# Two-token-tile groups of a layer norm, recurrence and routing kernel: all 24 products of a group in one piece, the next transposes behind them, and the score copy behind both normalise halves

## The chip, the cores and the metric

The kernel runs on one core of one Trainium2 chip. The metric is the device time of one execution, in microseconds (us), as the median of several runs. The engines are named as in the profile: PE is TensorE's matmul, PEld its weight load, DVE is VectorE, ACT is ScalarE, POOL is GpSimd, SP is SyncE, which only issues DMAs.

## The reference

```python
xn = layernorm(x)                                   # x: 4 x 2048 x 512, float32
# recurrence along the sequence, then a projection
h_t = h_(t-1) * A + xn_t                            # A: 512 decay factors
s = einsum('sbd,do->bso', hs, BC)                   # BC: 512 x 512
# top-1 routing over 8 experts
chosen = argmax(einsum('bsh,eh->bse', xn, gate_w))
ffn = xn + expert_w[chosen] @ xn                    # expert_w: 8 x 512 x 512
out = x + s * silu(ffn)
```

## The kernel before

The 8192 tokens are cut into 32 groups of 256, each of two halves of 128 tokens. The kernel has two stages. The first one goes over the groups: layer norm, recurrence, projection, routing, and for each token a row of normalised data in DRAM and a slot in a table sorted by expert. The second one takes 71 tiles of 128 tokens, sorted by expert, and multiplies each with its expert's matrix. The change lies in the first stage alone.

Every engine has its own instruction stream, written out by hand, and the streams are tied by semaphores. No planner moves anything: on each engine the steps run in the order of the text. With c for the group that PE multiplies, one pass does the following.

PE, in `group(it, c)`: `turn_x(c+1)` transposes the normalised x of group c+1, eight transposes, four for each half of the tokens, and each four wait for their half in `xn_ready`. `product_hi(c)` is two runs of eight 512-column products with the high part of the recurrent state, `product_lo(c)` two runs of four with the low part: 24 in all. `score_parts(c+1)` is the gate product of group c+1, four narrow products at once in different columns of the array. `scores(c+1)` transposes the result back, after ACT has copied it to SBUF (`part_copied`). `ranks(c)` counts tokens by expert. The order is turn, 16 high products, partial scores, 8 low products, scores, ranks. Groups 0 and 1 have an order of their own, and the last three are written out singly.

ACT, in `group(it, c)`: `block_high(c-1)` and `copy_tail(c+1)`; then `copy_head(c+1)`, which waits until DVE has scanned the first half of the columns; `take_s(c-1)`, a copy of two statistics and the two evictions of the products of group c-1; `high_part(c+1)`; `normalise(c+2, 0)` (whose first half also waits until the raw x of that group has been stored to DRAM), `copy_parts(c+1)`, the score copy, `normalise(c+2, 1)` and `root(c+3)`.

DVE, in `group(it, c)`: `scan(c+1)`, four recurrences, one for each 128 columns; `block_low(c-1)`; `statistics(c+3)` and `variance(c+3)`; `turn_w(c)`; `route(c+1)`, which holds the small steps of the standard deviation of group c+3, waits for `scores(c+1)` (`score_done`), and begins with `place(c, 0)`, which waits for `ranks(c)`.

POOL makes the low part of the state (`low_part`), the table's entries and their scatter. SP loops over `next_x(c)` (waits for `turn_x(c)`, then loads x of group c+4), `store_x(c+3)`, `load_w(c+2)` and `store_s(c)` (waits for the evictions of group c).

Of the kernel before, what the change touches and what calls it, by code (L numbers as in the profile page):

```python
# [35 lines left out]
def bass_recurrent_routed(nc, x_in, a_in, bc_in, gate_in, expert_in, out):  # L36
# [5 lines left out]
    TPG = 2  # L42
# [21 lines left out]
    TAIL = GROUPS - 3  # L64
# [17 lines left out]
    with ExitStack() as ctx:  # L82
        def sb(name, shape, dt):
            return ctx.enter_context(nc.sbuf_tensor(name, shape, dt))
# [93 lines left out]
        first = sb("first", [P, TPG], F32)  # L178
# [114 lines left out]
        def rounds(U, it, c, ring):  # L293
            return (U // ring) * it + c // ring


        def wait(engine, semaphore, count):
            if not (isinstance(count, int) and count <= 0):
                engine.wait_ge(semaphore, count)
# [251 lines left out]
        def _(act):  # L551
            def root(it, c):

                act.wait_ge(var_ready, 4 * it + c + 1)
                wait(act, shift_ready, 4 * it + c)
                nc.scalar.activation(std2[:, :], mv[:, c % 4, :, 1], ACT.Sqrt, bias=eps_col[:, 0:1],
                                     scale=4.0).then_inc(std_ready, 1)

            def normalise(it, c, t):

                if t == 0:
                    wait(act, x_stored[c % XR], 16 * (rounds(4, it, c, XR) - (1 if c % XR < XR - 1 else 0) + 1))
                    act.wait_ge(shift_ready, 4 * it + c + 1)
                xt = x_sb[:, c % XR, t]
                nc.scalar.activation(xt, xt, ACT.Identity, bias=shift[:, c % 2, t:t + 1],  # L565
                                     scale=mv[:, c % 4, t, 1:2]).then_inc(xn_ready, 1)
# [11 lines left out]
            def copy_parts(it, c):  # L578
                act.wait_ge(part_done, 4 * it + c + 1)
                wait(act, score_done, 4 * it + c)  # L580
                nc.scalar.copy(score_sb[:, :], part_ps).then_inc(part_copied, 1)

            def high_part(it, c):
                act.wait_ge(scan_done, CH * (4 * it + c + 1))
                wait(act, s_done, TPG * (4 * it + c - 1))
                nc.scalar.copy(hs_hi[c % 2], hs[:, c % 2]).then_inc(hi_done, 1)  # L586

            def block_high(it, c):
                act.wait_ge(wt_done, 4 * it + c + 1)
                nc.scalar.copy(block_of(w_hi, it, c), w_turned).then_inc(w_hi_done, 1)  # L590
# [36 lines left out]
            def group(it, c, start=False):  # L627
                if not start:
                    block_high(0, c - 1)
                copy_tail(it, c + 1)  # L630
                copy_head(it, c + 1)
                if not start:
                    take_s(it, c - 1)
                if start:
                    copy_parts(0, 1)
                high_part(it, c + 1)
                normalise(it, c + 2, 0)
                if not start:
                    copy_parts(it, c + 1)
                normalise(it, c + 2, 1)  # L640
                root(it, c + 3)

            for c in range(TAIL):
                group(0, c, start=(c == 0))
# [322 lines left out]
        def _(pe):  # L967
            pe.wait_ge(const_ready, 17)

            def turn_x(it, c):  # L970
                wait(pe, scan_done, CH * (4 * it + c))
                wait(pe, xnt_head, 4 * it + c)
                for t in range(TPG):
                    pe.wait_ge(xn_ready, TPG * (4 * it + c) + t + 1)
                    for k in range(CH):
                        last = nc.tensor.transpose(xt_ps[:, k, t * P:(t + 1) * P],
                                                   x_sb[:, c % XR, t, k * P:(k + 1) * P], ident[:, :])
                last.then_inc(xt_done, 1)

            def score_parts(it, c, placed=False):  # L980

                pe.wait_ge(xnt_tail, 4 * it + c + 1)
                pe.wait_ge(xnt_head, 4 * it + c + 1)
                wait(pe, slot_ready, 4 * it + c - (0 if placed else 1))
                wait(pe, onehot_ready, 4 * it + c)
                for k in range(CH):
                    last = nc.tensor.matmul(part_ps[k * COLS:(k + 1) * COLS], gate_col[:, k], xnt[:, k],
                                            start=True, stop=True)
                last.then_inc(part_done, 1)

            def scores(it, c):

                pe.wait_ge(part_copied, 4 * it + c + 1)
                for t in range(TPG):
                    last = nc.tensor.transpose(turned_ps[:, t, 0:USED], score_sb[0:USED, t * P:(t + 1) * P],
                                               ident[0:USED, 0:USED])
                last.then_inc(score_done, 1)

            def ranks(it, c, counted=False):

                pe.wait_ge(onehot_ready, 4 * it + c + 1)
                wait(pe, seen_ready, 4 * it + c)
                wait(pe, slot_ready, 4 * it + c)
                nc.tensor.matmul(rank_ps, ones[:, :], e_base[:, :, :], start=True, stop=False)
                for i in range(TPG):
                    nc.tensor.matmul(rank_ps, ones[:, :], seen[:, c % 2, i].unsqueeze(1).to_broadcast([P, TPG, E]),
                                     start=False, stop=False)
                for t in range(1, TPG):
                    for i in range(t):
                        nc.tensor.matmul(rank_ps[:, t], ones[:, :], onehot[:, c % 2, i], start=False, stop=False)  # L1010
                last = nc.tensor.matmul(rank_ps, before[:, :], onehot[:, c % 2], start=False, stop=True)
                if counted:
                    for i in range(TPG):
                        nc.tensor.matmul(count_ps, ones[:, :], seen[:, c % 2, i], start=(i == 0), stop=False)
                    for i in range(TPG):
                        last = nc.tensor.matmul(count_ps, ones[:, :], onehot[:, c % 2, i], start=False,
                                                stop=(i == TPG - 1))
                last.then_inc(rank_done, 1)

            def product_hi(it, c, t, first=False, part=range(CH)):  # L1020
                v = c % 2
                if t == 0:
                    pe.wait_ge(hi_done, 4 * it + c + 1)
                    wait(pe, s_taken, TPG * (4 * it + c - 1))
                for k in part:
                    if first and t == 0 and k % SIDE == 0:
                        pe.wait_ge(bc_lo_done, k // SIDE + 1)
                    left = hs_hi[v][:, k, t * P:(t + 1) * P]
                    nc.tensor.matmul(ps_s[:, 2 * v + t], left, bc_hi[:, k], start=(k == 0), stop=False)  # L1029
                    nc.tensor.matmul(ps_s[:, 2 * v + t], left, bc_lo[:, k], start=False, stop=False)  # L1030

            def product_lo(it, c, t):
                v = c % 2
                pe.wait_ge(lo_done, 4 * it + c + 1)
                for k in range(CH):
                    last = nc.tensor.matmul(ps_s[:, 2 * v + t], hs_lo[v][:, k, t * P:(t + 1) * P], bc_hi[:, k],  # L1036
                                            start=False, stop=(k == CH - 1))
                last.then_inc(s_done, 1)
# [15 lines left out]
            score_parts(0, 0)  # L1054
            scores(0, 0)

            def group(it, c, first=False):
                if first:
                    product_hi(it, c, 0, first=(c == 0))
                    turn_x(it, c + 1)  # L1060
                    product_hi(it, c, 1)
                    product_lo(it, c, 0)
                    score_parts(it, c + 1)
                else:
                    turn_x(it, c + 1)
                    product_hi(it, c, 0)
                    product_hi(it, c, 1)
                    score_parts(it, c + 1)
                    product_lo(it, c, 0)
                product_lo(it, c, 1)  # L1070
                scores(it, c + 1)
                ranks(it, c)

            for c in range(4):
                group(0, c, first=(c < 2))
            with pe.Fori(1, GROUPS // 4 - 1) as it:
                for c in range(4):
                    group(it, c)
            group(0, TAIL - 1)
            a, b, c = TAIL, TAIL + 1, TAIL + 2  # L1080
            turn_x(0, b)
            product_hi(0, a, 0)
# [100 lines left out]
```

## Time and profile before

| what | value |
|---|---|
| median of 3 runs | 511.56 us (510.81 to 511.59) |
| the profiled execution, its own time | 511.46 us |
| its span, first to last instruction | 509.7 us |
| PE busy | 490.1 us, 96% of the span |
| DVE busy | 409.7 us, 80% |
| ACT busy | 260.1 us, 51% |
| POOL busy | 323.2 us, 63% |

Busy time is the union of the instructions of an engine. Matmuls overlap in the pipeline, so a PE that is busy all the time can still be fed late or early. A group of the first stage is best read from one start of a step on PE to the next start of the same step. Line numbers in the rows are those of the kernel above. Several instructions of one line that follow each other stand in one row with their count.

### The profile page before, as it was taken

To read this page: it belongs to the slowest core of one execution; us is meant where nothing else is said; L and a number is where in the kernel's file an instruction comes from. 1 tells how busy PE (TensorE), PEld (TensorE's weight loads), DVE (VectorE), ACT (ScalarE), POOL (GpSimd) and SP (SyncE) were. 2 spreads that over 40 slices of the span, in tenths; PEclk is the share of its full clock that TensorE was granted. 3 is DMA by queue.
4 is the path that set the end of the run, shared out by engine and by line. 5 is a ranking of instruction groups with operands and counts; after the bars stand their busy time and mean duration, and the time that the engine had idled before them with its cause. 6 is when DMAs were issued, how large, how long until landed. Compare 5 with 4: busy or idle time off the path is not lost. (4 is left out here: it accounts for less than half of the span.)

```text
span 509.7 us, 10779 instructions
## 1 busy us (share of the span) xinstructions
PE 490.1 (96%) x2722; PEld 383.3 (75%) x2723; DVE 409.7 (80%) x1077; ACT 260.1 (51%) x500; POOL 323.2 (63%) x390
## 2 busy tenths in 40 slices
PE   7989999999999999999988999999999999999993
PEld 6667777777777777777766888888888888887782
DVE  5989999999899899999854887777777777767672
ACT  4676876776776776786532333333333333332330
POOL 2567667667667766777544667676666666666652
PEclk9999999999999999999999999999999999999998
DMA  7979678778778878776346677777777776767620
GB/s 235 351 254 278 216 259 265 223 252 257 233 245 254 246 235 250 245 240 207 109 136 250 218 246 225 228 238 260 237 229 229 227 238 216 234 186 232 212 84 9
DMA packets 65523, 114.53 MB, mean 225 GB/s; under 512 B 9914, under 2 KB 27962, under 8 KB 65488
## 3 DMA queue, kind: packets, MB, share of 16 engines
q1 hardware_dynamic: 47328, 62.46, 39.2%
q0 software_dynamic: 18160, 51.72, 31.9%
q14 instruction: 26, 0.21, 0.1%
q8 instruction: 9, 0.15, 0.1%
HBM read 66.21 MB, written 55.08 MB: 238 GB/s over the span
## 5 line engine op out<-in xcount | busy, mean ns | idle before, releaser
L1134 PE MATMUL ps_s<-w_hi,split 128*128 x284 | 118.4, 417 | 0.7 <-DVE split L929 0.4
L679 ACT ACTIVATE ps_s<-ps_s 128x512 f32<-128x512 f32 x71 | 41.3, 582 | 149.2 <-PE ps_s L1136 149.2
L526 POOL DMA_INDIRECT out_dram<-work x71 | 73.8, 1039 | 65.7 <-DVE work L942 54.1
L1135 PE MATMUL ps_s<-w_lo,split 128*128 x284 | 112.3, 396 | 0.0
L1136 PE MATMUL ps_s<-w_hi,split 128*128 x284 | 112.3, 395 | 0.0
L1029 PE MATMUL ps_s<-bc_hi,split 128*128 128x512 f32 x256 | 104.4, 408 | 0.7 <-ACT split L586 0.6
L424 POOL TENSOR_TENSOR split<-work,split 128x1024 fp32r<-128x1024 f32 x30 | 72.7, 2423 | 45.6 <-ACT split L586 45.6
L1030 PE MATMUL ps_s<-bc_lo,split 128*128 128x512 f32 x256 | 101.3, 396 | 0.0
L508 POOL DMA_INDIRECT work<-token_rows,work x70 | 74.9, 1070 | 28.4 <-issue 27.4
L442 POOL DMA_INDIRECT slot_table<-token_id,slot_id x64 | 63.5, 992 | 28.6 <-issue 24.5
L724 DVE TENSOR_TENSOR_SCAN work<-a_col,work,ps_xt 128x256 f32<-128x256 f32 x112 | 74.4, 722 | 0.0
L922 DVE TENSOR_SCALAR work<-work 128x512 f32<-128x512 f32 x70 | 38.7, 553 | 37.7 <-DMA work<-token_rows,work 36.8
L1036 PE MATMUL ps_s<-bc_hi,split 128*128 128x512 f32 x256 | 68.5, 408 | 0.0
L929 DVE TENSOR_TENSOR split<-ps_xt,split 128x512 fp32r<-128x512 f32 x71 | 48.9, 688 | 19.9 <-ACT split L674 19.6
L1136 PEld LDWEIGHTS ps_s<-w_hi,split 128*128 128x128 f32 x284 | 53.4, 188 | 12.6
L1134 PEld LDWEIGHTS ps_s<-w_hi,split 128*128 128x128 f32 x284 | 53.7, 189 | 12.0 <-issue 2.4
L1036 PEld LDWEIGHTS ps_s<-bc_hi,split 128*128 128x128 f32 x256 | 45.6, 188 | 21.1 <-issue 11.9
L1135 PEld LDWEIGHTS ps_s<-w_lo,split 128*128 128x128 f32 x284 | 53.6, 189 | 9.7
L1029 PEld LDWEIGHTS ps_s<-bc_hi,split 128*128 128x128 f32 x256 | 48.2, 188 | 11.8 <-issue 0.9
L1030 PEld LDWEIGHTS ps_s<-bc_lo,split 128*128 128x128 f32 x256 | 48.3, 189 | 9.9
L565 ACT ACTIVATE work<-work,shift,mv 128x512 f32<-128x512 f32 x64 | 52.9, 833 | 2.2 <-DMA token_rows<-work 1.2
L942 DVE TENSOR_TENSOR work<-work 128x512 f32<-128x512 f32 x71 | 49.2, 693 | 2.4
(125 smaller groups left out, 730.9 us busy)
## 6 DMA issues: line engine op xcount, KB each, us to landing
token_rows<-work SPq DMA_DIRECT2D x31, 528.0 KB, 3.2
work<-in_L_attn_inputs_dram SPq DMA_DIRECT2D x31, 512.0 KB, 4.8
token_rows<-work SPq DMA_DIRECT2D x29, 512.0 KB, 5.5
work<-in_L_ffn_expert_w_dram SPq DMA_DIRECT2D x128, 64.0 KB, 4.0
slot_table<-w_lo SPq DMA_DIRECT2D x1, 2080.0 KB, 13.5
token_rows<-in_L_attn_inputs_dram SPq DMA_DIRECT2D x3, 512.0 KB, 10.9
out_dram<-work POOLq DMA_INDIRECT x71, 3.3
work<-token_rows,work POOLq DMA_INDIRECT x70, 4.5
```

Of the source, the lines that this page charges most:

```text
L424: nc.gpsimd.tensor_tensor(hs_lo[c % 2], hs[:, c % 2], hs_hi[c % 2], ALU.subtract).then_inc(lo_done, 1)
L442: nc.gpsimd.indirect_dma_start(out=table_flat, out_offset=bass.IndirectOffsetOnAxis(ap=slot_id[:, u, t:t + 1], axis=0), in_=token_id[:, c ...
L508: nc.gpsimd.indirect_dma_start(out=row_sb[:, u], out_offset=None, in_=rows, in_offset=bass.IndirectOffsetOnAxis(ap=tok, axis=0), bounds_ch ...
L526: nc.gpsimd.indirect_dma_start(out=out_flat, out_offset=bass.IndirectOffsetOnAxis(ap=slot_tok[:, n:n + 1], axis=0), in_=o_sb[:, u], in_off ...
L565: nc.scalar.activation(xt, xt, ACT.Identity, bias=shift[:, c % 2, t:t + 1], scale=mv[:, c % 4, t, 1:2]).then_inc(xn_ready, 1)
L724: nc.vector.tensor_tensor_scan(hs[:, v, k, :], a_col[:, k:k + 1].to_broadcast([P, GT]), xt_ps[:, k, :], start, ALU.mult, ALU.add).then_inc ...
L1029: nc.tensor.matmul(ps_s[:, 2 * v + t], left, bc_hi[:, k], start=(k == 0), stop=False)
L1030: nc.tensor.matmul(ps_s[:, 2 * v + t], left, bc_lo[:, k], start=False, stop=False)
L1036: last = nc.tensor.matmul(ps_s[:, 2 * v + t], hs_lo[v][:, k, t * P:(t + 1) * P], bc_hi[:, k], start=False, stop=(k == CH - 1))
L1134: nc.tensor.matmul(z_ps[v], hi, wh, start=(k == 0), stop=False)
L1135: nc.tensor.matmul(z_ps[v], hi, wl, start=False, stop=False)
L1136: last = nc.tensor.matmul(z_ps[v], lo, wh, start=False, stop=(k == CH - 1))
```

## The change

In groups 4 to 27 PE runs all 24 products of the group, then the partial scores of the next group, then the transposes of the x two groups on, then the score transposes and the ranks. Since the transposes run a group earlier, those of group 5 are issued once ahead of the loop, and group 28 leaves its own out. On ACT the score copy of these groups stands behind both halves of normalise instead of between them. No instruction is added to or taken from any engine's work.

```diff
@@ ScalarE, group(it, c, start) @@
+                together = 4 <= c < TAIL - 1
                 high_part(it, c + 1)
                 normalise(it, c + 2, 0)
-                if not start:
+                if not start and not together:
                     copy_parts(it, c + 1)
                 normalise(it, c + 2, 1)
+                if together:
+                    copy_parts(it, c + 1)
                 root(it, c + 3)
@@ TensorE @@
-            def group(it, c, first=False):
+            def group(it, c, first=False, turned=False):
...
                 else:
-                    turn_x(it, c + 1)
+                    if not turned:
+                        turn_x(it, c + 1)
                     product_hi(it, c, 0)
                     product_hi(it, c, 1)
                     score_parts(it, c + 1)
...
+            def group_together(it, c):
+                for t in range(TPG):
+                    product_hi(it, c, t)
+                for t in range(TPG):
+                    product_lo(it, c, t)
+                score_parts(it, c + 1)
+                turn_x(it, c + 2)
+                scores(it, c + 1)
+                ranks(it, c)
+
             for c in range(4):
                 group(0, c, first=(c < 2))
+            turn_x(0, 5)
             with pe.Fori(1, GROUPS // 4 - 1) as it:
                 for c in range(4):
-                    group(it, c)
-            group(0, TAIL - 1)
+                    group_together(it, c)
+            group(0, TAIL - 1, turned=True)
```

## Rows read from the trace of the kernel before

**Rows 1.** Busy time by stretch: us, then PE, PEld, DVE, ACT, POOL; clock.

```profile
40.00:232.00 192.00, 192.00 (x1187) 146.12 (x1185) 175.77 (x614) 138.99 (x277) 134.30 (x180) 1.00 0.80 247
```

**Rows 2.** Waits, 40 to 232 us: total us, times, longest.

```profile
ACT xnt L576 <- DVE work L724: 38.1, 25, 1.8
...
DVE half L734 <- ACT std L556: 11.6, 25, 0.6
```

**Rows 3.** Timeline of PE: the scores of two groups 24 apart.

```profile
46.44 0.34 PE L995 MATMUL ps_gate<-ident,score_sb 104*128 104x104 f32 x2
...
228.72 0.34 PE L995 MATMUL ps_gate<-ident,score_sb 104*128 104x104 f32 x2
```

**Rows 4.** Timeline of one group, PE alone: start us, duration us.

```profile
130.07 0.34 PE L995 MATMUL ps_gate<-ident,score_sb 104*128 104x104 f32 x2
...
130.38 1.07 PE L976 MATMUL ps_xt<-ident,work 128*128 128x128 f32 x8
...
131.21 0.48 PE L1029 MATMUL ps_s<-bc_hi,split 128*128 128x512 f32 x1
...
131.52 0.39 PE L1030 MATMUL ps_s<-bc_lo,split 128*128 128x512 f32 x1
...
134.78 0.40 PE L1030 MATMUL ps_s<-bc_lo,split 128*128 128x512 f32 x1
...
135.11 0.64 PE L987 MATMUL ps_gate<-xnt,gate_col 128*32 128x256 f32 x8
...
135.68 2.13 PE L1036 MATMUL ps_s<-bc_hi,split 128*128 128x512 f32 x8
...
137.64 0.34 PE L995 MATMUL ps_gate<-ident,score_sb 104*128 104x104 f32 x2
```

**Rows 5.** Timeline from one group's scores to the next score copy.

```profile
122.48 0.34 PE L995 MATMUL ps_gate<-ident,score_sb 104*128 104x104 f32 x2
...
122.60 0.30 ACT L556 ACTIVATE std<-mv,eps_col 128x2 f32<-128x2 f32 x1
...
122.76 0.17 PE L1011 MATMUL ps_gate<-onehot,before 128*128 128x16 bf16 x1
...
123.04 0.18 DVE L757 TENSOR_TENSOR placed<-ps_gate,onehot 128x16 f32<-128x16 f32 x1
...
124.60 2.65 DVE L724 TENSOR_TENSOR_SCAN work<-a_col,work,ps_xt 128x256 f32<-128x256 f32 x4
...
126.01 0.59 ACT L576 COPY xnt<-ps_xt 128x512 f32<-128x512 f32 x1 [1.53 <-DVE work L724]
...
127.54 1.07 ACT L586 CAST split<-work 128x1024 fp32r<-128x1024 f32 x1
...
128.49 0.83 ACT L565 ACTIVATE work<-work,shift,mv 128x512 f32<-128x512 f32 x1
...
129.21 0.38 ACT L581 COPY score_sb<-ps_gate 128x256 f32<-128x256 f32 x1
...
129.46 0.84 ACT L565 ACTIVATE work<-work,shift,mv 128x512 f32<-128x512 f32 x1
```

**Rows 6.** Timeline of ACT and PE where a score copy came late.

```profile
30.10 0.81 ACT L565 ACTIVATE work<-work,shift,mv 128x512 f32<-128x512 f32 x1 [0.56 <-DMA token_rows<-work]
30.82 0.35 ACT L581 COPY score_sb<-ps_gate 128x256 f32<-128x256 f32 x1
...
31.22 0.40 PE L995 MATMUL ps_gate<-ident,score_sb 104*128 104x104 f32 x2 [1.53 <-ACT score_sb L581]
```

**Rows 7.** Timeline of PE near the end of the stage: transposes, then scores.

```profile
241.62 1.09 PE L976 MATMUL ps_xt<-ident,work 128*128 128x128 f32 x8
242.55 0.34 PE L995 MATMUL ps_gate<-ident,score_sb 104*128 104x104 f32 x2
```

**Rows 8.** Timeline, group at a sequence's start: the scan, then copy_head.

```profile
132.20 2.41 DVE L724 TENSOR_TENSOR_SCAN work<-a_col,ps_xt 128x256 f32<-128x256 f32 x4
...
133.48 0.59 ACT L576 COPY xnt<-ps_xt 128x512 f32<-128x512 f32 x1 [1.41 <-DVE work L724]
```

**Rows 9.** Timeline of ACT: both normalise halves of the last group.

```profile
238.97 1.52 ACT L565 ACTIVATE work<-work,shift,mv 128x512 f32<-128x512 f32 x2 [0.64 <-DMA token_rows<-work]
```

## The prediction

> **What bounds the kernel now.** I first took the table of busy time by stretch, since the change touches only groups 4 to 27. There PE is busy for 192.00 of 192.00 us, at the full granted clock of 2.4 GHz (1.00), while DVE and ACT have room [rows 1]. Next I read the list of waits of the same stretch. PE is not in it. ACT waits 25 times for DVE's scan, 38.1 us in all, and DVE 25 times for ACT's root, 11.6 us [rows 2]. So PE sets the pace, and the other engines wait with slack. The scores of the group before this stretch of 24 and those of its last one start at 46.44 and 228.72 us: 182.28 us for 24 groups, 7.595 us each [rows 3].
>
> Then I read the timeline of one group on PE, from scores to scores [rows 4]: scores and ranks take 0.31 us (130.07 to 130.38), the eight transposes 0.83, the sixteen high products 3.90, the partial scores 0.57, the eight low products 1.96. Together that is 7.57, so there is no gap.
>
> The last view is the timeline of all engines from one group's scores on [rows 5], since a wait is about to be moved. It shows a loop through three engines that PE's own work hides today. The scores start at 122.48. DVE's first step that needs them and the ranks starts at 123.04, 0.56 later. Its routing steps lead to the scan at 124.60, 1.56 later. When half of the scan is done, ACT's copy_head starts at 126.01 (1.41). ACT then works without a gap through copy_head, the statistics and two evictions to high_part at 127.54 (1.53), to the first normalise at 128.49 (0.95) and to the score copy at 129.21 (0.72). That copy ends 0.38 later, and PE starts 0.05 after such a copy's end: 30.82 + 0.35 = 31.17 and 31.22 in the one place where PE was seen to wait for it [rows 6]. The sum is 7.16 us: the next scores could start 0.43 us before PE gets to them. That is the slack on which the change draws.
>
> **The change, part by part.** *Products in one piece, on PE.* A run of products starts with one long step, 131.21 to 131.52 (0.31), then 14 steps from 131.52 to 134.78, 0.233 each, and 0.33 from the last product to the partial scores [rows 4]. Twenty-four in one piece: 0.31 + 22 x 0.233 + 0.33 = 5.77, against 3.90 + 1.96 = 5.86 now. The break that goes is worth 0.09. The partial scores take 0.57 as before. The transposes are now followed by scores instead of products. Near the stage's end the trace has that order, 241.62 to 242.55, 0.93 us [rows 7], against 0.83 in front of products. I take 0.93; the other bound is 0.83. With 0.31 for scores and ranks, PE's own work becomes 0.31 + 5.77 + 0.57 + 0.93 = 7.58, or 7.48 at the other bound. On PE alone the change moves the group by between -0.09 and +0.01.
>
> *The transposes of the x two groups on, ahead of the scores.* In the old order these transposes run behind the scores, so a late normalise cannot hold the scores back. In the new one the scores stand behind a wait for the second normalise half. That closes the loop at a later point: scores of c+1, route and scan on DVE, copy_head, evictions, high_part and both normalise halves of c+3 on ACT, second half of the transposes of c+3, scores of c+2. It takes 0.56 + 1.56 + 1.41 + 1.53 + 0.95 + 0.72 to the start of the second normalise, which now stands where the score copy stood, then 0.84 for it: 7.57 [rows 5]. Then 0.05 to PE, and half of the transposes and the step to the scores, half of 0.93 = 0.47. **The loop is 8.09 us long**, against 7.58 of PE's work, so it sets the pace. The lower bound takes half of 0.83 for the last step, 8.03. The upper one takes for the step from ACT to PE the 0.11 that DVE needed after the last rank product (122.76 + 0.17 = 122.93 to 123.04), 8.15.
>
> Of what is queued behind this wait: on PE the scores, the ranks and the next group's products; behind the scores, all of DVE's routing and so its next scan. PE reaches the transposes 0.31 + 5.77 + 0.57 = 6.65 after the scores, where the first normalise half ends at 6.73 + 0.12 = 6.85, so it loses some 0.25 there and the rest ahead of the second half.
>
> *The score copy behind both halves.* It starts 0.72 after the second normalise, at 7.45, ends at 7.83 and frees PE at 7.88, before the transposes end: the wait for it costs nothing while the transposes cover it, and if they did not it would make a loop of 7.88.
>
> *The root behind that copy.* It starts 0.25 after the copy (129.21 to 129.46 is the spacing today [rows 5]), at 7.70, and ends 0.30 later at 8.00. DVE's standard deviation wants it ahead of the place step, which cannot start before 8.09 + 0.56. Cost nothing, with 0.5 us of cover.
>
> *Queues.* No step that moves issues a DMA. SP's load of the x four groups on waits for a transpose that now comes earlier, but in SP's order it stands behind the store that waits for the evictions, which keep their place in ACT's order. ACT's copy_tail is freed earlier, which gains nothing, since copy_head behind it waits for the scan. POOL's low part follows high_part by the same time and has half a group to spare.
>
> *The ends.* The first changed group carries an additional set of transposes: PE works 0.31 + 0.83 + 5.77 + 0.57 + 0.93 = 8.41 there, 0.82 above 7.595. The other 23 take 8.09, 0.495 above: 11.4. In groups 8, 16 and 24 a sequence starts and the scan reaches its half in 1.28 instead of 1.41 us [rows 8]: three times -0.13, -0.4. Group 28, without its transposes, could run at 7.16, 0.43 under; I count nothing of it, because the last normalise waits for a store anyway [rows 9], and keep -0.45 for the lower bound.
>
> **The sum:** 0.82 + 11.4 - 0.4 = +11.8 us on the profiled execution's own 511.46 (span 509.7 and 1.8 around it): 523.3 us. The median of the runs shown, 511.56, is 0.1 higher, within their spread. Bounds: 23 x 0.435 + 0.82 - 0.4 - 0.45 = +10.0 and 23 x 0.555 + 0.82 = +13.6, so 521.4 to 525.1.
>
> **The rivals.** *PE keeps the pace.* If the loop were shorter than PE's work, the group would take 7.58 and the time stay at 511 us, or 7.48 and 24 x -0.1 = -2.4 us, 509.1. For it: PE is never seen waiting in the stretch, and its stream gets denser. Against it: every term of the loop is either work or a measured handover with nothing idle in it, and 0.5 us would have to vanish. It decides at a loop of 7.6. Chance 0.09, of which 0.05 faster.
>
> The Trainium skill, in TensorE: Matmul & The Clock Gate (part 2, What happens when you issue a matmul, with Single matmul latency and Back-to-back issue gap), speaks for this rival: a matmul alone pays its fill and drain, (398 + N)/2.4 ns, while in a stream the next one covers it and only N/2.4 + 2.5 ns are left. By that, one break fewer is worth some 163 ns as an estimate, 24 times 3.9 us, and the time would be 507.6 us; the row says 0.09 us, and mostly taken back. No page speaks of what the transposes then wait for.
>
> *A longer loop.* The first normalise half also waits for a store of raw x; that cost 0.56 us once [rows 6] and 0.64 at the stage's end [rows 9]. If the new order brought it into every group, it would lie in the loop: 23 x 0.6 = 13.8 more, 537 us. Against it: the list of waits of the 24 groups holds none of it today [rows 2], and longer groups give a store more time. Chance 0.04.
>
> *A shorter loop.* If the second half of the transposes hid better than I think, the score copy's 7.88 would be the bound: 23 x 0.285 + 0.4 = +7, 518.4. Chance 0.07.
>
> *The order does nothing*, since PE's queue might do other work in the wait: excluded as far as the trace goes, for where the copy was late, PE stood for 1.53 us with ranks and transposes behind it [rows 6]. It is part of the first rival's chance.
>
> **How the numbers follow.** The loop at its own price has 0.80, the rivals 0.09, 0.04 and 0.07. The time is that of the loop, 523.3. The range starts at the shorter loop and ends some way above the loop's upper bound: 518.4 to 526.5. Faster by over 0.2% (about 1 us, what a measurement of this kernel tells from no change) 0.05, within it 0.04, slower 0.91.
>
> **What would show it.** Scores to scores 8.09 us in groups 5 to 27. On PE idle time of some 0.5 us a group ahead of the transposes, released by the normalise of line 565, its two halves 0.72 us apart. Partial scores right behind a run of 24 products. DVE's place step still 0.56 behind the scores, so that its idle time ahead of the routing grows. The second stage as long as before. The prediction is wrong if DVE's scan starts less than 2.1 us after the scores, if ACT is not the last to release the transposes, or if PE's granted clock falls in the new gaps.

## The result, and the profile after

The changed kernel takes 523.25 us (median of 6 runs, 521.82 to 524.96), the kernel before 511.08 us in the same series (6 runs, 509.87 to 511.59): a ratio of 1.0241, 95% interval 1.0219 to 1.0262. The forecast was 523.3 us. The profiled execution took 523.53 us, its span is 521.8 us, 12.1 more than before.

Busy time by stretch, with the columns of [rows 1]:

```profile
40.00:244.00 204.00, 200.07 (x1193) 147.68 (x1191) 177.04 (x616) 136.84 (x277) 134.01 (x180) 1.00 0.76 233
```

PE is no longer busy all the time: 3.9 us of the stretch are gone from it, and that is a low count, since overlapping matmuls hide part of each gap. The granted clock is still 1.00, the 2.4 GHz level. The waits of the changed kernel, 50 to 240 us (total us, times, longest), answer to [rows 2]:

```profile
ACT xnt L576 <- DVE work L727: 62.6, 24, 2.7
...
PEld ps_xt L979 <- ACT work L565: 20.5, 46, 0.7
DVE half L737 <- ACT std L556: 10.8, 23, 0.6
DVE placed L760 <- PE ps_gate L1014: 10.5, 23, 0.5
...
PE ps_xt L979 <- ACT work L565: 2.7, 15, 0.2
```

Two waits are new: the transposes wait for normalise, 46 times in 23 groups, that is for both halves, and DVE's place step waits for PE's ranks, 0.46 us a group. In that stretch of the kernel before, no other engine made PE wait. One wait for PE has gone with the new order, that of ACT's copy_tail for the transposes (waits of the kernel before, 40 to 232 us):

```profile
ACT xnt L572 <- PE ps_xt L976: 13.6, 26, 0.7
```

ACT, which lies on the path, waits longer than before: 2.6 us a group, all of it for the scan, instead of 1.5 for the scan and 0.5 for the transposes. An engine that stands idle for a third of the stretch (136.84 of 204 us busy) is part of what holds the group up.

The timeline of PE, the scores of groups 4, 5, 28 and 29, answers to [rows 3]:

```profile
46.67 0.34 PE L998 MATMUL ps_gate<-ident,score_sb 104*128 104x104 f32 x2
...
55.08 0.35 PE L998 MATMUL ps_gate<-ident,score_sb 104*128 104x104 f32 x2
...
240.80 0.34 PE L998 MATMUL ps_gate<-ident,score_sb 104*128 104x104 f32 x2
...
247.96 0.40 PE L998 MATMUL ps_gate<-ident,score_sb 104*128 104x104 f32 x2 [0.24 <-ACT score_sb L581]
```

The first changed group takes 8.41 us, the next 23 take 185.72, 8.075 each on average (8.09 or 8.10, but 7.97, 7.97 and 7.91 where a sequence starts), and group 28 takes 7.16. The 24 groups together take 194.13 us, 11.85 more than before.

One group of the changed kernel, timeline from scores to scores, answers to [rows 4, 5]:

```profile
127.81 0.34 PE L998 MATMUL ps_gate<-ident,score_sb 104*128 104x104 f32 x2
...
128.12 0.47 PE L1032 MATMUL ps_s<-bc_hi,split 128*128 128x512 f32 x1
...
128.37 0.17 DVE L760 TENSOR_TENSOR placed<-ps_gate,onehot 128x16 f32<-128x16 f32 x1 [0.45 <-PE ps_gate L1014]
...
129.93 2.65 DVE L727 TENSOR_TENSOR_SCAN work<-a_col,work,ps_xt 128x256 f32<-128x256 f32 x4
...
131.34 0.59 ACT L576 COPY xnt<-ps_xt 128x512 f32<-128x512 f32 x1 [2.66 <-DVE work L727]
...
132.87 1.07 ACT L586 CAST split<-work 128x1024 fp32r<-128x1024 f32 x1
...
133.82 1.53 ACT L565 ACTIVATE work<-work,shift,mv 128x512 f32<-128x512 f32 x2
133.89 0.64 PE L990 MATMUL ps_gate<-xnt,gate_col 128*32 128x256 f32 x8
...
134.70 1.36 PE L979 MATMUL ps_xt<-ident,work 128*128 128x128 f32 x8 [0.18 <-ACT work L565]
135.24 0.37 ACT L581 COPY score_sb<-ps_gate 128x256 f32<-128x256 f32 x1
135.40 0.42 PEld L979 LDWEIGHTS ps_xt<-ident,work 128*128 128x128 f32 x4 [0.28 <-ACT work L565]
...
135.90 0.34 PE L998 MATMUL ps_gate<-ident,score_sb 104*128 104x104 f32 x2
```

Read down the loop: place step 0.56 after the scores, scan 1.56 later, copy_head 1.41, high_part 1.53, normalise 0.95. Both halves end 1.53 after that, at 135.35. PE loads the second half's weights 0.05 later, and 0.50 after that the scores start: 8.09 us. The 24 products take 5.77 (128.12 to 133.89). The transposes could have started 0.57 after the partial scores, at 134.46, and start at 134.70.

### The profile page after: what moved, and what is told of

Its sections match the earlier page's. It is cut to its first block and busy times, and to the rows that moved or that the text cites. A ratio compares the mean times of both kernels' runs of the same rounds, so it can differ in the third digit from the quotient of the medians.

```text
span 521.8 us, 10785 instructions
## 1 busy us (share of the span) xinstructions
PE 498.5 (96%) x2722; PEld 385.1 (74%) x2723; DVE 411.8 (79%) x1077; ACT 257.5 (49%) x500; POOL 321.0 (62%) x390
## 5 line engine op out<-in xcount | busy, mean ns | idle before, releaser
L1032 PE MATMUL ps_s<-bc_hi,split 128*128 128x512 f32 x256 | 104.4, 408 | 0.7 <-ACT split L586 0.5
L424 POOL TENSOR_TENSOR split<-work,split 128x1024 fp32r<-128x1024 f32 x30 | 71.6, 2386 | 47.3 <-ACT split L586 47.3
L1039 PE MATMUL ps_s<-bc_hi,split 128*128 128x512 f32 x256 | 66.1, 399 | 0.0
L1039 PEld LDWEIGHTS ps_s<-bc_hi,split 128*128 128x128 f32 x256 | 47.5, 188 | 13.3 <-issue 2.1
L1032 PEld LDWEIGHTS ps_s<-bc_hi,split 128*128 128x128 f32 x256 | 48.0, 188 | 12.2 <-issue 0.9
L576 ACT COPY xnt<-ps_xt 128x512 f32<-128x512 f32 x32 | 18.8, 588 | 72.2 <-DVE work L727 72.2
```

The source lines that it names most:

```text
L424: nc.gpsimd.tensor_tensor(hs_lo[c % 2], hs[:, c % 2], hs_hi[c % 2], ALU.subtract).then_inc(lo_done, 1)
```

## The experiments

All kernels give their times beside the kernel before on the same chip; ratios are to it.

**The score copy back between the halves.** On ScalarE only:

```diff
-                together = 4 <= c < TAIL - 1
+                together = False
```

> TensorE keeps the order of the changed kernel, ScalarE puts the score copy back between the two normalise halves. Theory (the loop scores, route and half scan, copy_head, evictions, high_part, both normalise halves, second half of the transposes, scores sets the pace): the second normalise half starts later, at 6.79 + 0.25 = 7.04 instead of 6.73 after the scores, ends at 7.88, and the group becomes 8.40 us instead of 8.09; 0.82 + 23 x 0.805 - 0.4 = 18.9 us above the kernel before, about 530. Rival (the score copy behind both halves is what holds the scores back): the loss goes away, 511 to 514.

It took 531.23 us, ratio 1.0374 (1.0355 to 1.0392). The groups are 8.41 to 8.43 us apart. Timeline:

```profile
128.54 0.64 PE L990 MATMUL ps_gate<-xnt,gate_col 128*32 128x256 f32 x8
...
129.24 0.37 ACT L581 COPY score_sb<-ps_gate 128x256 f32<-128x256 f32 x1
129.35 0.42 PEld L979 LDWEIGHTS ps_xt<-ident,work 128*128 128x128 f32 x4 [0.66 <-ACT work L565]
...
129.51 0.81 ACT L565 ACTIVATE work<-work,shift,mv 128x512 f32<-128x512 f32 x1
130.38 0.42 PEld L979 LDWEIGHTS ps_xt<-ident,work 128*128 128x128 f32 x4 [0.61 <-ACT work L565]
...
130.88 0.34 PE L998 MATMUL ps_gate<-ident,score_sb 104*128 104x104 f32 x2
```

The score copy is done at 129.61, 1.27 us before the scores start. What the scores wait for is the second half of the transposes, whose normalise ended at 130.32. So the copy's place behind both halves is not what costs; it saves 0.33 us a group of what the transposes' place costs. The chain is not quite the one of the changed kernel: PE's partial scores end at 129.18 (128.54 + 0.64), the copy starts 0.06 later, and the second half of normalise stands behind the copy. In line with that, the groups at a sequence's start, where the scan is quicker, are no shorter than the others here.

**The evictions ahead of copy_head**, in groups 4 to 27:

```diff
                 copy_tail(it, c + 1)
+                if together:
+                    take_s(it, c - 1)
                 copy_head(it, c + 1)
-                if not start:
+                if not start and not together:
                     take_s(it, c - 1)
```

> The changed kernel with the statistics copy and the two evictions of the group before moved on ScalarE ahead of copy_head, into the time in which ScalarE waits for the scan. Theory: 1.05 us of work leaves the loop, but high_part then waits for the end of the scan, 4.85 instead of 5.06 after the scores, so the group is 7.88 us and the time 0.82 + 23 x 0.285 - 0.4 = 7.0 us above the kernel before, about 518.3. Rival (TensorE itself is slower in the new order, or the score copy's place is the cause): no change against the changed kernel, about 523.

It took 516.48 us, ratio 1.0101 (1.0070 to 1.0131), more than half of the loss back without a change on PE. The groups are 7.75 to 7.79 us apart from the third on (7.58 or 7.59 where a sequence starts), 0.1 less than worked out. Timeline of ACT:

```profile
120.31 0.59 ACT L576 COPY xnt<-ps_xt 128x512 f32<-128x512 f32 x1 [1.54 <-DVE work L729]
121.58 1.05 ACT L586 CAST split<-work 128x1024 fp32r<-128x1024 f32 x1 [0.69 <-DVE work L729]
122.54 1.51 ACT L565 ACTIVATE work<-work,shift,mv 128x512 f32<-128x512 f32 x2
```

high_part now comes 1.27 instead of 1.53 after copy_head and waits for the scan's end, as expected. It starts 4.74 after the scores (116.84) instead of 4.85: the scan stands 1.50 behind the place step instead of 1.56, and high_part starts 0.03 after its end (118.90 + 2.65 = 121.55), where the expectation has room for 0.08.

**Both normalise halves ahead of high_part as well**, TensorE as in the changed kernel:

```diff
-                high_part(it, c + 1)
+                if not together:
+                    high_part(it, c + 1)
                 normalise(it, c + 2, 0)
...
                 normalise(it, c + 2, 1)
                 if together:
+                    high_part(it, c + 1)
                     copy_parts(it, c + 1)
```

> TensorE's order of the changed kernel as it is. On ScalarE the evictions stand ahead of copy_head and both normalise halves ahead of high_part. Theory: the second normalise half ends some 5.6 us after the scores, the loop is shorter than TensorE's own 7.58 us, TensorE is fed without a gap, and the time is that of the kernel before within 1 us, 511 to 512. Rival (24 products in one piece, or the transposes ahead of the scores, cost time on TensorE): stays well above, 517 to 523.

It took 514.21 us, ratio 1.0052 (1.0032 to 1.0071). Most groups are 7.58 us apart, PE's own work to the hundredth, so the new order on PE costs nothing when it is fed. The total is 2.4 us above the kernel before, where at most 1 was expected. Four groups took 7.91 to 8.06, each behind a turn of PE's loop, and group 28 took 8.07. Timeline of PE at such a turn:

```profile
108.82 0.17 PE L1018 MATMUL ps_gate<-onehot,before 128*128 128x16 bf16 x1
109.16 0.49 PE L1036 MATMUL ps_s<-bc_hi,split 128*128 128x512 f32 x1 [0.17 <-issue]
```

The step from ranks to products is 0.34 us there and 0.03 elsewhere (116.72 to 116.75); at the five turns it is 0.04, 0.34, 0.49, 0.35 and 0.36. In the changed kernel it is 0.16 to 0.21 at the turns and lies in time that PE waits anyway. Another limit stands behind these gaps: DVE's scans are 7.70 us apart here (119.19 to 126.89). The next kernel shows what that is.

**That loop written out**, and the ScalarE order of group 28 like that of the others:

```diff
-            with pe.Fori(1, GROUPS // 4 - 1) as it:
-                for c in range(4):
-                    group_together(it, c)
+            for c in range(4, TAIL - 1):
+                group_together(0, c)
```

> The kernel with the evictions ahead of copy_head and both normalise halves ahead of high_part, in groups 4 to 28 instead of 4 to 27, and TensorE's loop over groups written out, so that nothing turns back every fourth group. Theory: the 0.33 us between ranks and products that show in every fourth group of that kernel are TensorE's loop turning back, and go (4 x 0.33); group 28 falls from 8.07 to about 7.5 us; together 2 us less, 512, still not below the kernel before by more than 0.2%. Rival (the longer groups come from elsewhere): 514.

It took 517.53 us, ratio 1.0109 (1.0092 to 1.0125): a miss. The gaps at the turns are gone and group 28 takes 6.95, but from group 10 on every group takes 7.63 to 7.71 instead of 7.58. From the scores of group 4 to those of the last group it is 204.59 us against 204.08 with the loop. Timeline of this kernel:

```profile
126.85 2.66 DVE L731 TENSOR_TENSOR_SCAN work<-a_col,work,ps_xt 128x256 f32<-128x256 f32 x4
...
128.26 0.59 ACT L576 COPY xnt<-ps_xt 128x512 f32<-128x512 f32 x1 [1.49 <-DVE work L731]
...
128.75 1.52 ACT L565 ACTIVATE work<-work,shift,mv 128x512 f32<-128x512 f32 x2
...
130.17 1.03 ACT L586 CAST split<-work 128x1024 fp32r<-128x1024 f32 x1
...
131.28 2.39 POOL L424 TENSOR_TENSOR split<-work,split 128x1024 fp32r<-128x1024 f32 x1 [1.94 <-ACT split L586]
...
131.52 0.20 PEld L1002 LDWEIGHTS ps_gate<-ident,score_sb 104*128 104x128 f32 x2 [0.16 <-ACT score_sb L581]
...
132.67 1.02 DVE L744 SCALAR_TENSOR_TENSOR half<-mv,half 128x2 f32<-128x2 f32 x1
```

These rows close another loop, through DVE, ACT and GpSimd: from the scan to copy_head 1.41, to normalise 0.49, to high_part 1.42, to GpSimd's subtraction 1.11, to its end 2.39, and 0.88 from such an end to the next scan (125.97 to 126.85), since a small step of DVE's routing ends only with the subtraction (the last section shows that). That is 7.70 us. The score copy stands behind high_part, and from group 10 on the scores mostly start 0.05 after it (131.11 + 0.36 = 131.47 to 131.52), so this loop sets the pace. With the loop over groups kept, the scans are 7.70 apart as well; there the scores start 0.34 after the end of the copy behind a turn, 0.22 and 0.09 in the two groups that follow (116.44, 124.02 and 131.60), and the gap at the next turn gives the distance back. So without the gaps PE only meets the other limit. This rests on the rows; no run took that loop apart.

The other 4 us of the span come later, in the second stage, where this execution's granted clock is 0.96 in two stretches (250 to 290 and 450 to 490 us) that show 1.00 with the loop. The clock is not all of it, for the run of this kernel with a mean granted clock of 0.996 took 516.79 us, and the one with the loop 514.05 at the same 0.996; the rest was not followed.

**Ranks ahead of the scores**, on top of the kernel with normalise first:

```diff
                 turn_x(it, c + 2)
+                pe.wait_ge(part_copied, 4 * it + c + 2)
+                ranks(it, c)
                 scores(it, c + 1)
-                ranks(it, c)
```

> The kernel with the evictions ahead of copy_head and both normalise halves ahead of high_part, and on TensorE in groups 4 to 27 the ranks ahead of the scores, so that the scores no longer stand right behind the transposes. Theory: the step from the transposes to the scores cost 0.93 instead of 0.83 us because of what follows, so a group falls from 7.58 to about 7.50 us, some 1.8 us in all, 512 to 513. Rival (the 0.1 us belongs to the scores themselves, wherever they stand): no change, about 514.

It took 514.72 us, ratio 1.0067 (1.0043 to 1.0091): no gain. The total could hardly show one, since DVE's scans are 7.70 us apart here too. But from the transposes to the ranks it is still 0.93 us, so the additional 0.1 does not belong to the scores alone. It does not belong to the partial scores ahead of the transposes either: the kernel with the low products inside the loop (further down) has products behind those transposes, and there the step from the second half's weights to what follows is 0.42 us, where the changed kernel has 0.50 in front of scores:

```profile
75.72 0.42 PEld L979 LDWEIGHTS ps_xt<-ident,work 128*128 128x128 f32 x4 [0.28 <-ACT work L565]
...
76.14 2.12 PE L1039 MATMUL ps_s<-bc_hi,split 128*128 128x512 f32 x8
```

So the 0.1 comes with what follows the transposes: scores and ranks cost it alike, products do not.

**No cover for the score copy**: transposes behind scores and ranks, the copy between the halves:

```diff
                 score_parts(it, c + 1)
-                turn_x(it, c + 2)
                 scores(it, c + 1)
                 ranks(it, c)
+                turn_x(it, c + 2)
```

> 24 products in one piece and the partial scores behind them, but the transposes of the x two groups on behind scores and ranks, and the score copy between the normalise halves as in the kernel before. Theory: the scores wait for no normalise half, but nothing on TensorE covers the round trip of the score copy: partial scores 0.64, 0.07 to ScalarE, copy 0.38, 0.05 back, so the group is 0.31 + 0.83 + 5.77 + 1.14 = 8.05 us and the time 24 x 0.455 = 10.9 us above the kernel before, about 522. Rival (only the place of the transposes costs): as the kernel before, about 511.

It took 525.95 us, ratio 1.0286 (1.0262 to 1.0309). Timeline of PE:

```profile
60.71 0.64 PE L990 MATMUL ps_gate<-xnt,gate_col 128*32 128x256 f32 x8
61.84 0.40 PE L998 MATMUL ps_gate<-ident,score_sb 104*128 104x104 f32 x2 [0.49 <-ACT score_sb L581]
62.26 1.09 PE L979 MATMUL ps_xt<-ident,work 128*128 128x128 f32 x8
```

The round trip is 1.13 us (1.14 expected). The group is 8.17 rather than 8.05, because scores that start from a stop take 0.42 to the transposes instead of 0.31. With 24 products in one piece, what stands between partial scores and scores has to cover that trip; the transposes do, and bring their own wait.

**The low products inside the loop**:

```diff
-                for t in range(TPG):
-                    product_lo(it, c, t)
                 score_parts(it, c + 1)
                 turn_x(it, c + 2)
+                for t in range(TPG):
+                    product_lo(it, c, t)
                 scores(it, c + 1)
```

> The changed kernel with the 8 low products put back behind the partial scores and the transposes of the x two groups on: 16 products, partial scores, transposes, 8 products, scores, ranks. TensorE has the same work in every group, with one break more. Theory: the low products now stand in the loop, between the last normalise half and the scores: 7.57 + 0.05 + 0.41 + 0.03 + 1.96 = 10.02 us a group, 24 x 2.425 - 0.4 = 57.8 us above the kernel before, about 569. Rival (the cost comes from how TensorE's work is cut, not from what its scores wait for): 0.1 us a group either way, 521 to 526.

A single run: 574.94 us, where the kernel before took 511.77. Most groups are 9.95 us apart, against 10.02 worked out, with the same work on PE. Six of the groups take 11.2 to 11.3, which puts the total above the 569 expected. Busy time by stretch of such a group's end, after PE had waited 2.04 us for normalise:

```profile
64.80:68.20 3.40, 3.40 (x13) 2.74 (x12) 0.17 (x1) 1.06 (x2) 0.84 (x3) 0.62 1.00 286
```

The granted clock is 0.62 there, most of it at the 1.2 GHz level, and the eight low products take 2.97 us to the scores (65.16 to 68.13) instead of 1.95 (76.14 to 78.09).

**A small copy on ScalarE, inside the loop, outside it, and in the kernel before.** The copied constant is used by nothing:

```diff
                 high_part(it, c + 1)
+                if together:
+                    nc.scalar.copy(junk[:, :, :], ident[:, :].unsqueeze(1).to_broadcast([P, 2, P]))
                 normalise(it, c + 2, 0)
```

> The changed kernel with one more small copy (a constant, 128 x 256 elements, used by nothing) on ScalarE in groups 4 to 27, between high_part and the first normalise half, that is inside the loop. A copy of that size takes 0.25 to 0.3 us of ScalarE. Theory: the loop and so each group grow by that, 8.09 to 8.35 us or a little more, 6 to 7 us in all, about 530. Rival (TensorE or VectorE sets the pace of the changed kernel, ScalarE is only 49% busy): no change, about 523.

> The changed kernel with the same additional copy on ScalarE in the same groups, but between copy_tail and copy_head, where ScalarE waits some 2.6 us for the scan. Theory: outside the loop, no change, about 523. Rival (any more work on ScalarE costs): 6 to 7 us more, as inside the loop.

> The kernel before with the same additional copy on ScalarE in the same groups between high_part and the first normalise half. Theory: the loop of the kernel before has 0.43 us of slack, of which the copy takes 0.25 to 0.3, so TensorE still sets the pace and the time stays within 0.2% of the kernel before. Rival (no slack there, the loop already counts): 6 to 7 us more.

In the changed kernel inside the loop: 529.46 us, ratio 1.0351 (1.0329 to 1.0373), groups 8.39 or 8.40 us apart, 0.30 more, which is what the copy takes of ScalarE. Between copy_tail and copy_head: 522.28 us, ratio 1.0212 (1.0189 to 1.0235), groups 8.09 apart. The same 0.3 us costs all or nothing by its place alone.

In the kernel before: 517.38 us, ratio 1.0122 (1.0100 to 1.0145). That is a miss: I had found 0.43 us of slack there. Timeline:

```profile
124.57 0.37 ACT L582 COPY score_sb<-ps_gate 128x256 f32<-128x256 f32 x1
124.82 0.83 ACT L566 ACTIVATE work<-work,shift,mv 128x512 f32<-128x512 f32 x1
125.54 0.30 ACT L557 ACTIVATE std<-mv,eps_col 128x2 f32<-128x2 f32 x1
...
125.87 0.17 DVE L737 RECIPROCAL half<-std 128x2 f32<-128x2 f32 x1 [0.76 <-ACT std L557]
125.95 0.17 DVE L760 TENSOR_TENSOR placed<-ps_gate,onehot 128x16 f32<-128x16 f32 x1
```

The place step stands on DVE behind a step that waits for root, and root stands on ACT behind the second normalise half. This is a second loop, and in the kernel before it is 7.58 us long, by [rows 5] and two more rows of its timeline:

```profile
121.88 0.84 ACT L565 ACTIVATE work<-work,shift,mv 128x512 f32<-128x512 f32 x1
...
122.94 0.17 DVE L734 RECIPROCAL half<-std 128x2 f32<-128x2 f32 x1 [0.45 <-ACT std L556]
```

From the copy to the second half it is 0.25, 0.72 to root (121.88 to 122.60), 0.34 to the step that waits for it (122.94), 0.10 to the place step, then 1.56, 1.41, 1.53, 0.95 and 0.72 back to the copy. It was as long as PE's work, with no slack at all. A test of that, root ahead of the second half and the copy still in the loop:

```diff
-                normalise(it, c + 2, 1)
+                if c < 4 or c >= TAIL - 1:
+                    normalise(it, c + 2, 1)
                 root(it, c + 3)
+                if 4 <= c < TAIL - 1:
+                    normalise(it, c + 2, 1)
```

> The kernel before with the same additional copy on ScalarE inside the loop that cost 6 us, and with root moved ahead of the second normalise half in the same groups. Theory as mended after that miss: the kernel before has a second loop, through root, the standard deviation on VectorE, the place step, the scan, copy_head, evictions, high_part, normalise, score copy and second normalise half back to root, 7.58 us long and so without slack; without the second normalise half in it, it is 6.86, and with the copy 7.17. The copy is then hidden but for some 0.06 us at the second half of the transposes: 511 to 513. Rival (the copy delays the scores themselves, or any work on ScalarE costs): still about 517.

It took 513.49 us, ratio 1.0034 (1.0014 to 1.0055), a little above what was expected: the larger part of the 6 us is back, and the second loop is the cause for that part. The groups average 7.67 us, 0.08 above the kernel before, 1.9 us in all. Of that 1.25 us lies at the five turns of PE's loop, where the step from ranks to transposes takes 0.21 to 0.41 us, against 0.02 to 0.11 at the same turns of the kernel before; why it is longer here was not followed.

## Why the prediction was right

*The loop.* Right in mechanism and size: 8.09 us worked out, 8.09 measured, term by term within 0.03. The last step was 0.50 instead of 0.47, and the second normalise half ended 0.03 sooner. That it is this loop is shown from both sides: 0.30 more on one leg makes each group 0.30 longer, the same work off the loop costs nothing, evictions taken out of it shorten the group, 1.96 us of products put into it lengthen it by 1.86, and with the evictions and the normalise halves out of it most groups take PE's own 7.58.

*Products in one piece.* 5.77 worked out and measured. With the loop out of the way PE's own group is 7.58 us between the turns, as forecast, no faster than before. The break that went is taken back by the transposes' 0.93. The break was worth 0.09. The 163 ns that the prediction estimated for it from the Trainium skill (TensorE: Matmul & The Clock Gate, part 2, Single matmul latency and Back-to-back issue gap) do not show here.

*The score copy behind both halves.* Right that it costs nothing: it ends at 135.61, before the transposes do. With it between the halves the group is 0.33 longer.

*The slack of the kernel before.* This step failed, without an effect on the number. I took 0.43 us of slack from the loop through the score copy. The loop through root had none, so it was wrong that PE alone set the pace and the other engines waited with slack. I had costed root only in the new order, where it is indeed hidden: its loop has the same steps in another order there, 7.58 again, against 8.09.

*The ends.* The first group at 8.41 and the three starts of a sequence (-0.12, -0.12 and -0.18, where I took -0.13) were right. Group 28 did run at 7.16, 0.44 under, and I had counted nothing; the next group gave half of it back, 6.44 instead of 6.23. The sum leaves out these 0.2 us, and the runs spread from 521.82 to 524.96, so it is luck that 523.3 and 523.25 agree to 0.05; that the group is 8.09 is not.

*The rivals.* PE did not keep the pace. No group of the stretch waited for a store. The shorter loop of 7.88 did not come up, because the second half of the transposes hides behind nothing. No version with 24 products in one piece was found that beats the kernel before: the best, with normalise first, is 0.52% slower.

## What to carry to other kernels

Before a step is moved in front of another on the busiest engine, follow what it waits for all the way round: if the chain comes back to a step behind it in the same group, the sum of that chain is the new time of a group, whatever the busy shares say. Work it out by start-to-start distances of one group, and look for every such chain, also those that another wait covers by a hundredth. Work then comes off the loop best in the engine that waits, by moving what does not depend on the loop into its wait.

## What the runs showed of the hardware that was not expected

In the kernel with normalise first, one small step on VectorE, with two operands in SBUF, took 718 ns on average instead of 173. Its timeline beside GpSimd's:

```profile
231.16 2.39 POOL L424 TENSOR_TENSOR split<-work,split 128x1024 fp32r<-128x1024 f32 x1 [1.92 <-ACT split L586]
...
232.54 1.02 DVE L744 SCALAR_TENSOR_TENSOR half<-mv,half 128x2 f32<-128x2 f32 x1
```

It ends at 233.56, where GpSimd's subtraction of two SBUF operands ends (233.55); the one that starts at 109.61 ends at 110.62, and GpSimd's subtraction there at 110.61. In all 24 groups of this order the two ends lie 0.01 or 0.02 us apart, while the step takes anything from 0.46 to 1.10 us. Since high_part came later in the group, the subtraction had slid over the routing. The steps of routing before it, which read PSUM or one SBUF operand, were not held. The Trainium skill, in SBUF — State Buffer, section Who interferes with whom, gives the port pair that VectorE and GpSimd share as the only place where engines contend, and as an exclusive lock; its section SBUF: two separate sides says that a VectorE operation with two SBUF inputs and a GpSimd operation that reads SBUF exclude each other for a whole instruction; the trace agrees. This hold is 0.85 of the 0.91 us by which group 28, where ACT still has its old order, is above 7.16 (8.07), and a link of the 7.70 us loop that showed when PE's loop was written out.

Where PE's loop over groups turns back, the step behind the ranks is longer, by an amount that differs from kernel to kernel: 0.04 to 0.49 us with normalise first and 0.16 to 0.21 in the changed kernel, both in front of products, 0.02 to 0.11 in the kernel before and 0.21 to 0.41 with root moved, both in front of transposes. Written out, the step is 0.02 or 0.03 in every group. What sets the amount is not shown.

A granted clock below 1.00 showed in groups 4 to 28 only in the kernel with the low products inside the loop, where PE stood for some 2 us a group. Where it stood for some 0.5 us a group, as in the changed kernel, or 0.8, as with the score copy between the halves, the clock stayed at its upper level.
